# Two transformer layers on one core: signs, stripe loads, layernorm pieces and accumulation steps placed anew

## The chip, the cores and the metric

One core of one Trainium2 chip. The metric is device time in microseconds (us) of one execution of the whole program. The median of the kernel before is taken over 3 runs.

## The reference

Two post-norm layers over x of 4 batches x 512 tokens x 512 features, float32. What is computed, cut to what matters:

```python
def attn(x, Wqkv, bqkv, Wo, bo):               # one head, d = 128
    q, k, v = split(x @ Wqkv + bqkv)
    return softmax(q @ k.T / sqrt(d)) @ v @ Wo + bo

def bitlinear(x, w, scale):                    # ternary weights
    thr = mean(abs(w)) * 0.7
    return x @ (sign(w) * (abs(w) > thr) * scale).T

def ffn0(x):                                   # hidden width 2048
    return bitlinear(silu(bitlinear(x, gate_w)) * bitlinear(x, up_w), down_w)

def ffn1(x):                                   # hidden width 1376
    dq = nf4 quantize and dequantize of w1, w2, w3, blocks of 64, absmax scaling
    return (silu(x @ dq1.T) * (x @ dq2.T)) @ dq3.T

x = layernorm(x + attn0(x)); x = layernorm(x + ffn0(x))
x = layernorm(x + attn1(x)); x = layernorm(x + ffn1(x))
```

## The kernel before, in words

The five engines each have their own instruction stream, written out by hand in the order in which they run, and semaphores tie them. There are four stages: attention of layer 0 over four batches, the first FFN (FFN0) in 64 tiles (16 hidden tiles of 128 for each of 4 batches, tile n = 16 b + j), attention of layer 1, and the second FFN (FFN1) in 44 tiles.

**TensorE (PE).** In `attention(l)` each batch b has scores, the QKV projection of batch b+1, the transposes of the probabilities (L893), the product with V (L901) and the output projection (L924). `sums(b)` (L905) adds up the absolute values of one ternary matrix. After the last QKV come `gate_up(l, 0)` and `gate_up(l, 1)`, the first two FFN tiles. In `ffn0` (L1055) tile n is gate (8 matmuls, L963), up (8 matmuls, L972) and `down0(n - 2)` (8 matmuls, L1037). The gate waits until the product of tile n-2 is in SBUF (`f.h >= n - 1`). `t_groups(0, n, 0)` puts transposes between gate and up, `t_groups(0, n, 1)` behind up. A group of kind "w" transposes four (or three) 128x128 blocks of a dequantized weight stripe of layer 1 (L1014), a group of kind "x" four blocks of a normalized batch (L928). All groups use one PSUM bank, and each waits until VectorE has read the group before (`t_lo`, `t_free` L1002). Group 2 of stripes 1 and 2 also holds a product with `mdiag` and waits for `v_mdiag >= s + 1` (L1017).

**Where groups stand.** `T_PLAN` (L103) puts the three groups of stripe s at tiles `DONE_AT[s] + 4`, +5, +6 (place 0), and the four of x number i at the tiles from `X_AT` (L101), place 1. x number 1 to 3 are batches 1 to 3 of FFN0, 4 to 6 batches 0 to 2 of layer 1's attention, 9 to 11 batches 1 to 3 of FFN1. An x group waits for the normalization with that number (`ln`).

**The NF4 steps.** Beside FFN0 ten stripes of layer 1's FFN weights (128x1408) are quantized and dequantized, 8 steps a stripe. `CUM0` (L78) says how many of the 80 steps are done by tile n: 19 of the 61 tiles from 3 on have two steps, spread evenly, the others one. One step is a `height` on ScalarE (L650 or L641, with a `whole` ahead of it on ScalarE, L633, or on GpSimd, L507) and an accumulation on VectorE (`steps` L1281: L1293, the first of a stripe L1291). `FIRST_AT` and `DONE_AT` follow from CUM0 and place GpSimd's `norm` (L483, two tiles ahead of a stripe's first step) and `dequant` (L492, one tile behind its last).

**VectorE (DVE)** has in tile n: the w group's residual (L1270), `silu_up` (L1278), one step, the x group's residual (L1255), the second step if there is one, and then what is due: at j == 4 of batches 1 to 3 the layernorm of FFN0's output (four `bn_stats` L1190, four aggregations, ten small operations of `rsqrt`), which first waits until GpSimd has added all four tiles of x (`ff[0].xb`); at tiles in MAX_AT a block maximum (`absmax` L1305); at 9 and 17 the row scales; at 19 the maximum of layer 1's QKV weights (`wqkv1_max` L1349) and with it `max_diag(2)` (L1144), which is the third `v_mdiag`.

**ScalarE (ACT)** has `sum_abs` and `ternary` (the sign of a rounded chunk, L570) of the 12 chunks of the ternary weights in the attention stage, between the exps and copies, and in a tile silu (L663), groups' copies (L624, L610), steps, `hi0` (L671) and at j 6 and 7 `normalize` (L605). `a_tern` counts the signs: FFN0's first gate waits for 8, its first down for 12. **GpSimd (POOL)** has `lo0` (L480), the quantizer's part, and at j == 2 and 3 of the next batch `add_x` (L525) of two tiles each. **SyncE (SP)** issues the loads in order: after 8 signs the seven stripes for the block maxima (`amx`, in the space of raw chunks 3 to 7), after the first maximum `amx[0]` again, after 12 signs the first two stripes for the steps (`nraw`, in the space of chunks 8 and 9).

Of the kernel before, what the change touches and what calls it, by code (L numbers as in the profile page):

```python
# [75 lines left out]

STRIPES0 = 10
CUM0 = [max(0, NQ * STRIPES0 * (n - 2) // (N0 - 3)) for n in range(N0)]  # L78
CUM1 = [NQ * STRIPES0 + min(2 * NQ, max(0, 2 * NQ * (n - 3) // 12)) for n in range(N1)]

# [20 lines left out]
X_AT = [(0, 3, 1), (0, 9, 2), (0, 28, 3), (0, 24, 4), (0, 40, 5), (0, 56, 6), (1, 2, 9), (1, 6, 10), (1, 13, 11)]  # L101
# [9 lines left out]
MAX_AT = {2: 0, 4: 1, 6: 2, 8: 3, 10: 7, 12: 4, 14: 5, 16: 6}  # L111
MAX3_AT = {34: 0, 38: 1, 42: 2, 46: 3}
RC_COUNT = {s: i + 1 for i, s in enumerate(list(MAX_AT.values()) + [NSTR + c for c in MAX3_AT.values()])}
# [6 lines left out]
def build(nc, io):  # L120
    ctx = ExitStack()
    with ctx:
# [244 lines left out]
        def _(sp):  # L367
# [45 lines left out]
            for s in range(7):  # L413
                sp.dma_start(amx[s], io["w12n"][s]).then_inc(s_amx[s], 16)
            sp.wait_ge(v_am, 1)
            sp.dma_start(amx[0], io["w12n"][7]).then_inc(s_amx[0], 16)
# [4 lines left out]
            sp.wait_ge(a_tern, NCH)  # L421
            load_stripe(0)
            load_stripe(1)
            sp.wait_ge(at[0].y_rd, B * TT)
# [30 lines left out]
        def _(pool):  # L455
# [71 lines left out]
            for n in range(N0):  # L527
# [4 lines left out]
                if b >= 1 and j == 2:  # L532
                    add_x(b - 1, (0, 1))
                if b >= 1 and j == 3:
                    add_x(b - 1, (2, 3))
# [21 lines left out]
        def _(act):  # L557
# [155 lines left out]
            sum_abs(9)  # L713
            q_evac(0, 3)
            ternary(2)
            ternary(3)
            ternary(4)
            pt_copy(0, 2)
            x_hi(at[0], 0)
            o_evac(0, 2)  # L720
            normalize(1, 1, range(TT))
            exps(0, 3)
            ternary(5)
            ternary(6)
            ternary(7)
# [23 lines left out]
            for n in range(2, N0):  # L749
# [8 lines left out]
                if j in (6, 7):  # L758
                    normalize(3 + b, B - 1 if b == 0 else b - 1, (0, 1) if j == 6 else (2, 3))
# [350 lines left out]
        def _(dve):  # L1110
# [487 lines left out]
```

## Time and profile before

| | us |
|---|---|
| median of 3 runs (lowest to highest) | 959.57 (959.42 to 964.65) |
| the profiled execution, its time | 959.99 |
| the profiled execution, its span in the trace | 958.2 |
| PE busy | 900.9 (94%) |
| DVE busy | 532.1 (56%) |
| ACT busy | 491.3 (51%) |
| POOL busy | 377.7 (39%) |

Matmuls are pipelined and a busy PE is not PE at its peak: a group of eight 128x512 matmuls is shown with 1.89 us, but the next group starts 1.73 us after it. "[3.79 <-DVE big L1270]" at the end of a timeline row says that the engine sat idle for 3.79 us before the row, until DVE's instruction of line 1270 released it. The tile numbers in the text are counted from the groups of the PE timeline and the plan in the code. Line numbers in rows are those of the kernel before.

### The profile page before, as it was taken

Reading aid. Unit: us, or ns where it says so; the run is one execution under the profiler, and the core shown is the slowest. Engines: PE = TensorE matmul, PEld = TensorE weight load, DVE = VectorE, ACT = ScalarE, POOL = GpSimd, SP = SyncE. Lnnn points to the kernel's source line nnn. Section 1 sums busy time; section 2 is a strip of 40 time slices with the busy share of each in tenths; the row PEclk is TensorE's granted clock in tenths of the full one; section 3 lists DMA queues with packets and bytes.
Section 4 is the critical chain, followed back from the end, with each engine's and each line's share of the span. In section 5 each row is a group of like instructions: output and inputs, shape, how many; then the busy total and the mean of one; then the engine's idle time right before and its main releaser. Section 6 shows DMA issues by size and latency. Waiting matters only on the chain.

```text
span 958.2 us, 11475 instructions
## 1 busy us (share of the span) xinstructions
PE 900.9 (94%) x4260; PEld 442.7 (46%) x4260; DVE 532.1 (56%) x861; ACT 491.3 (51%) x638; POOL 377.7 (39%) x235
## 2 busy tenths in 40 slices
PE   8998869899899979999899999999999999999996
PEld 4555434444344434444445555545444444444442
DVE  1487546878776967786654665855621411231145
ACT  4577647666678756775863344578730123022110
POOL 0564324657765674567564520246430021012000
PEclk9999889999999989999999999999999999999999
DMA  9940530001100201101001000000000001000101
GB/s 354 417 178 0 212 113 1 32 30 34 31 31 1 91 1 61 61 1 31 30 1 32 1 1 1 0 1 1 1 1 1 1 1 45 1 0 1 44 35 54
DMA packets 9991, 46.23 MB, mean 48 GB/s; under 512 B 1488, under 2 KB 2256, under 8 KB 7120
## 3 DMA queue, kind: packets, MB, share of 16 engines
q1 hardware_dynamic: 9360, 44.46, 12.2%
q10 hardware_dynamic: 576, 1.05, 0.3%
q8 instruction: 34, 0.56, 0.2%
q14 instruction: 21, 0.17, 0.1%
HBM read 41.31 MB, written 4.19 MB: 47 GB/s over the span
## 4 chain that ended last, share of the span: by engine, by line
PE 57%; issue 11%; POOL 11%; DVE 10%; ACT 5%; DMA 3%; SPq 2%; DVEq 2%; ACTq 0%; POOLq 0%
PE bank L972 14%; PE bank L963 14%; PE bank L1090 12%; POOL attn L480 4%; PE bank L849 4%; PE bank L1037 3%; POOL attn L507 3%; DVE big L1293 2%; PE bank L924 2%; DMA sc_bc<-dsc_in 2%; PE bank L882 2%; PE bank L901 2%; PE bank L928 2%; POOL x_nat L525 2%; POOL big L499 2%
## 5 line engine op out<-in xcount | busy, mean ns | idle before, releaser
L963 PE MATMUL bank<-x_reg,big 128*128 128x512 f16 x1040 | 244.1, 381 | 7.7 <-issue 5.9
L972 PE MATMUL bank<-x_reg,big 128*128 128x512 f16 x1040 | 246.4, 384 | 0.0
L480 POOL TENSOR_TENSOR attn<-sring,attn 128x512 f16<-128x512 f32 x64 | 111.5, 1741 | 158.8 <-ACT attn L671 158.8
L1278 DVE SCALAR_TENSOR_TENSOR sring<-bank,u_sc,sring 128x512 f32<-128x512 f32 x108 | 80.3, 744 | 155.5 <-PE bank L972 146.6
L963 PEld LDWEIGHTS bank<-x_reg,big 128*128 128x128 fp8e4 (+1 forms) x1040 | 102.2, 98 | 131.8 <-issue 12.6
L972 PEld LDWEIGHTS bank<-x_reg,big 128*128 128x128 fp8e4 (+1 forms) x1040 | 102.9, 99 | 119.4 <-issue 5.1
L663 ACT ACTIVATE sring<-bank,g_sc 128x512 f32<-128x512 f32 x108 | 73.5, 680 | 129.7 <-PE bank L963 125.6
L1037 PE MATMUL bank<-big,attn 128*128 128x512 fp8e4 x512 | 125.0, 389 | 2.5 <-issue 1.7
L549 POOL TENSOR_TENSOR attn<-sring,attn 128x512 f16<-128x512 f32 x24 | 30.1, 1255 | 159.6 <-ACT attn L687 159.6
L1293 DVE TENSOR_TENSOR big<-big 128x1408 f32<-128x1408 f32 x36 | 69.5, 1930 | 32.9 <-ACT big L650 32.5
L1037 PEld LDWEIGHTS bank<-big,attn 128*128 128x128 f16 x512 | 50.9, 100 | 61.0 <-issue 7.6
L1293 DVE TENSOR_TENSOR big<-big,attn 128x1408 f32<-128x1408 f32 x40 | 74.6, 1865 | 3.0 <-ACT attn L650 2.8
L633 ACT ACTIVATE attn<-big 128x1408 uint8<-128x1408 f32 x48 | 65.7, 1369 | 8.8 <-POOL big L490 8.8
L605 ACT ACTIVATE x_nat<-x_nat,nv 128x512 f32<-128x512 f32 x60 | 44.2, 801 | 48.9 <-DVE nv L1186 48.9
L671 ACT ACTIVATE attn<-sring 128x512 f16<-128x512 f32 x64 | 40.0, 625 | 52.1 <-DVE sring L1278 51.9
L1090 PE MATMUL bank<-big,attn 128*128 128x512 f16 (+1 forms) x288 | 63.8, 379 | 0.0
L507 POOL TENSOR_SCALAR attn<-big 128x1408 uint8<-128x1408 f32 x36 | 60.7, 1687 | 3.0
L650 ACT ACTIVATE big<-attn 128x1408 f32<-128x1408 uint8 x36 | 49.4, 1372 | 19.6 <-POOL attn L507 19.6
L464 POOL TENSOR_TENSOR x_nat<-x_nat,w_reg 128x512 f32<-128x512 f32 x32 | 39.5, 1270 | 47.6 <-DMA x_nat<-x_nat_in 33.0
L849 PE MATMUL bank<-x_reg,w_reg 128*128 128x512 f16 (+1 forms) x160 | 51.8, 480 | 6.8 <-DMA x_reg<-x_T_in 4.5
L650 ACT ACTIVATE attn<-attn 128x1408 f32<-128x1408 uint8 x40 | 54.8, 1369 | 0.0
L1501 DVE TENSOR_TENSOR attn<-bank,sc_bc 128x512 f32<-128x512 f32 x16 | 11.1, 692 | 74.8 <-PE bank L1090 74.8
(144 smaller groups left out, 1072.4 us busy)
## 6 DMA issues: line engine op xcount, KB each, us to landing
big<-w_in SPq DMA_DIRECT2D x24, 704.0 KB, 4.3
big<-gate_T_in SPq DMA_DIRECT2D x4, 1024.0 KB, 11.4
big<-up_T_in SPq DMA_DIRECT2D x4, 1024.0 KB, 21.7
x_nat<-x_nat_in SPq DMA_DIRECT2D x4, 1024.0 KB, 22.4
big<-down_T_in SPq DMA_DIRECT2D x4, 1024.0 KB, 20.0
x_reg<-x_T_in SPq DMA_DIRECT2D x3, 1024.0 KB, 19.7
out<-x_nat SPq DMA_DIRECT2D x3, 1024.0 KB, 4.3
x_reg<-x_T_in ACTq DMA_DIRECT2D x4, 256.0 KB, 5.6
```

The lines of the kernel that those rows point to most:

```text
L480: pool.tensor_tensor(lring[:, n % 4, :], sring[:, n % 2, :], hring[:, n % 4, :], ALU.subtract).then_inc(ff[0].lo, 1)
L507: pool.tensor_scalar(t_pool[tile_of(m)[0]], nraw[s % 2], scale, offset, ALU.mult, ALU.add).then_inc(nf.tp, 1)
L633: act.activation(t_act[tile_of(m)[0]], nraw[s % 2], ACT.Relu, scale=scale, bias=offset).then_inc(nf.ta, 1)
L650: act.activation(rise[phase][m % 2], t, ACT.Relu, scale=factor, bias=both).then_inc(nf.rel, 1)
L663: act.activation(sring[:, n % 2, :], gate_ps(n)[:, :], ACT.Silu, scale=sc).then_inc(f.silu, 1)
L849: m = pe.matmul(X[part][:, :], w[:, kt, part * D:(part + 1) * D], x[:, kt, :], start=(i == 0), stop=(i == last))
L963: m = pe.matmul(gate_ps(n)[:, :], w, x, start=(i == 0), stop=(i == len(ops[0]) - 1))
L972: m = pe.matmul(up_ps(n)[:, :], w, x, start=(i == 0), stop=(i == len(ops[1]) - 1))
L1037: m = pe.matmul(Y[t][:, :], ring[:, n % 4, t * P:(t + 1) * P], td[:, j, :], start=(j == 0 and part == 0), stop=(j == NT0 - 1 and part == 1))
L1090: m = pe.matmul(Y[t][:, :], hp[0:rows, t * P:(t + 1) * P], wp[0:rows, j, :], start=(j == 0 and part == 0), stop=(j == NT1 - 1 and part == 2))
L1278: STT(out=sring[:, n % 2, :], in0=up_ps(n)[:, :], scalar=sc, in1=sring[:, n % 2, :], op0=ALU.mult, op1=ALU.mult).then_inc(f.h, 1)
L1293: TTo(acc, acc, rise[phase][m % 2], ALU.subtract if pair(q)[4] < 0 else ALU.add).then_inc(nf.stt, 1)
```

## The change

VectorE in the attention of layer 0: `ffn0_scales` moves from batch 0 to batch 1, `down_sum(10)` stays in batch 1, `down_sum(11)` moves up in batch 2, and the block maximum of stripe 0 moves from tile 2 to batch 3. The other maxima come two tiles earlier or stay. ScalarE's signs come earlier. SyncE loads `nraw` 0 and 1 after 10 signs and ahead of `amx` 4 to 6. The layernorm of FFN0 stands in three pieces at j 4, 5 and 6 and its normalization at j 8 and 9; GpSimd adds one tile of x in each of j 2 to 5. CUM0 keeps one step per tile with a second one in 19 tiles: 5, 7, 9, 11, 13, 15, 19, 24, 26, 28, 30, 35, 40, 42, 44, 46, 51, 56, 58. So `DONE_AT` of the stripes 0 to 9 becomes 8, 13, 19, 26, 31, 38, 44, 50, 56, 63 (before 9, 15, 21, 27, 33, 39, 45, 51, 57, 63). x groups start at other tiles. `wqkv1_max` with `max_diag(2)` moves from tile 19 to 24. In layer 1's attention `rsqrt` stands ahead of `k_evac`.

```diff
 STRIPES0 = 10
-CUM0 = [max(0, NQ * STRIPES0 * (n - 2) // (N0 - 3)) for n in range(N0)]
+TWO_STEPS = ([n for n in range(5, NT0, 2)] + [NT0 * b + j for b in range(1, B) for j in (3, 8, 10, 12, 14)])[:NQ * STRIPES0 - (N0 - 3)]
+CUM0 = [sum(1 + (i in TWO_STEPS) for i in range(3, n + 1)) for n in range(N0)]
...
-X_AT = [(0, 3, 1), (0, 9, 2), (0, 28, 3), (0, 24, 4), (0, 40, 5), (0, 56, 6), (1, 2, 9), (1, 6, 10), (1, 13, 11)]
+X_AT = [(0, 3, 1), (0, 9, 2), (0, 20, 3), (0, 27, 4), (0, 43, 5), (0, 59, 6), (1, 3, 9), (1, 7, 10), (1, 13, 11)]
...
-MAX_AT = {2: 0, 4: 1, 6: 2, 8: 3, 10: 7, 12: 4, 14: 5, 16: 6}
+MAX_AT = {2: 1, 4: 2, 6: 3, 8: 7, 10: 4, 12: 5, 14: 6}
...
             sp.wait_ge(a_tern, 8)
-            for s in range(7):
+            for s in range(4):
                 sp.dma_start(amx[s], io["w12n"][s]).then_inc(s_amx[s], 16)
...
+            sp.wait_ge(a_tern, 10)
+            load_stripe(0)
+            load_stripe(1)
+            for s in range(4, 7):
+                sp.dma_start(amx[s], io["w12n"][s]).then_inc(s_amx[s], 16)
             sp.wait_ge(v_am, 1)
             sp.dma_start(amx[0], io["w12n"][7]).then_inc(s_amx[0], 16)
...
-            sp.wait_ge(a_tern, NCH)
-            load_stripe(0)
-            load_stripe(1)
...
-                if b >= 1 and j == 2:
-                    add_x(b - 1, (0, 1))
-                if b >= 1 and j == 3:
-                    add_x(b - 1, (2, 3))
+                if b >= 1 and 2 <= j < 2 + TT:
+                    add_x(b - 1, (j - 2,))
...
             sum_abs(9)
+            ternary(2)
             q_evac(0, 3)
-            ternary(2)
             ternary(3)
             ternary(4)
+            ternary(5)
             pt_copy(0, 2)
             x_hi(at[0], 0)
+            ternary(6)
             o_evac(0, 2)
             normalize(1, 1, range(TT))
+            ternary(7)
             exps(0, 3)
-            ternary(5)
-            ternary(6)
-            ternary(7)
+            ternary(8)
             pt_copy(0, 3)
             act.wait_ge(v_sc0, 1)
             silu(0, 0)
-            ternary(8)
+            ternary(9)
             o_evac(0, 3)
             hi0(0)
             silu(0, 1)
+            ternary(10)
+            hi0(1)
+            ternary(11)
             normalize(2, 2, range(TT))
-            hi0(1)
-            ternary(9)
-            ternary(10)
-            ternary(11)
...
-                if j in (6, 7):
-                    normalize(3 + b, B - 1 if b == 0 else b - 1, (0, 1) if j == 6 else (2, 3))
+                if j in (8, 9):
+                    normalize(3 + b, B - 1 if b == 0 else b - 1, (0, 1) if j == 8 else (2, 3))
...
+                if b == 2:
+                    down_sum(11)
                 if b + 1 < B:
                     k_evac(0, b + 1)
...
                     pt_copy(0, b)
+                    absmax(0)
                     silu_up(0, 0)
                     rsqrt(b - 1, slice(0, TT)).then_inc(ln_st, 1)
                 if b == 2:
                     x_lo(at[0], 0)
-                if b in (1, 2):
-                    down_sum(9 + b)
+                if b == 1:
+                    ffn0_scales()
+                    down_sum(10)
                 if b < 3:
                     threshold(b)
-                if b == 0:
-                    ffn0_scales()
...
                 if b >= 1 and j == 4:
+                    dve.wait_ge(ff[0].xb, 4 * b - 2)
+                    wait(dve, ln, 4 * (2 + b))
+                    ln_stats(3 + b, b - 1, (0, 1))
+                if b >= 1 and j == 5:
                     dve.wait_ge(ff[0].xb, 4 * b)
-                    layernorm(3 + b, b - 1)
+                    ln_stats(3 + b, b - 1, (2, 3))
+                if b >= 1 and j == 6:
+                    rsqrt(3 + b, slice(0, TT)).then_inc(ln_st, 1)
                 if n in MAX_AT:
                     absmax(MAX_AT[n])
-                if n == 9:
+                if n == 7:
                     w12_scales(0)
...
-                if n == 17:
+                if n == 16:
                     w12_scales(1)
-                if n == 19:
+                if n == 24:
                     wqkv1_max()
                     max_diag(2, fac[:, 4:5])
...
                 if b + 1 < B:
-                    k_evac(1, b + 1)
                     if b:
                         rsqrt(6 + b, slice(0, TT)).then_inc(ln_st, 1)
+                    k_evac(1, b + 1)
```

## Rows read from the trace of the kernel before

**Rows 1.** The page, part 1: busy time of PE.
```profile
PE 900.9 (94%) x4260; PEld 442.7 (46%) x4260; DVE 532.1 (56%) x861; ACT 491.3 (51%) x638; POOL 377.7 (39%) x235
```
**Rows 2.** Windows, FFN0 tiles 2 to 63: us, busy (xcount) by engine, clock, DMA.
```profile
117.28:505.01 387.73, 355.58 (x1677) 168.78 (x1676) 277.66 (x345) 267.79 (x311) 226.05 (x123) 0.97 0.10 34
```
**Rows 3.** Timeline of PE, the last tile of FFN0: start, duration, what.
```profile
499.83 1.89 PE L963 MATMUL bank<-x_reg,big 128*128 128x512 f16 x8
...
505.01 5.34 PE L849 MATMUL bank<-x_reg,w_reg 128*128 128x512 f16 x24
```
**Rows 4.** Timeline of PE, attention of layer 0 and the first FFN0 tiles.
```profile
45.11 1.10 PE L849 MATMUL bank<-x_reg,w_reg 128*128 128x512 f32 x2 [1.65 <-ACT attn L582]
...
86.16 0.35 PE L910 MATMUL bank<-asum,ones 128*128 128x4 f32 x2 [0.74 <-DVE asum L1126]
...
99.57 3.57 PE L963 MATMUL bank<-x_reg,big 128*128 128x512 f16 x8 [5.85 <-issue]
...
122.59 1.89 PE L1037 MATMUL bank<-big,attn 128*128 128x512 fp8e4 x8 [1.70 <-issue]
...
140.16 1.12 PE L928 MATMUL bank<-idf,x_nat 128*128 128x128 f32 x4 [6.62 <-DVE x_reg L1255]
141.07 3.62 PE L1037 MATMUL bank<-big,attn 128*128 128x512 fp8e4 x8
```
**Rows 5.** Timeline of ACT, the last three signs.
```profile
117.00 5.49 ACT L570 ACTIVATE big<-big 128x2048 fp8e4<-128x2048 f32 x3
```
**Rows 6.** Timeline of SP's queue, the first two nraw loads.
```profile
126.28 0.91 SPq L419 DMA_DIRECT2D big<-w_in  x2
```
**Rows 7.** Timeline of POOL, the first norm.
```profile
133.17 2.55 POOL L490 TENSOR_TENSOR big<-big,rc 128x1408 f32<-128x1408 f32 x1 [14.85 <-DMA big<-w_in]
```
**Rows 8.** Groups by line, DVE, 117 to 505 us: busy us, mean ns, idle before.
```profile
L1293 DVE TENSOR_TENSOR big<-big,attn 128x1408 f32<-128x1408 f32 x39 | 72.3, 1853 | 2.9 <-ACT attn L650 2.7
L1293 DVE TENSOR_TENSOR big<-big 128x1408 f32<-128x1408 f32 x29 | 58.1, 2004 | 28.0 <-ACT big L650 27.7
```
**Rows 9.** Timeline of DVE, tile 19, a tile with two steps and wqkv1_max.
```profile
231.09 0.74 DVE L1278 SCALAR_TENSOR_TENSOR sring<-bank,u_sc,sring 128x512 f32<-128x512 f32 x1
...
239.38 1.75 DVE L1349 TENSOR_REDUCE fac<-big 128x1 f32<-128x1536 f32 x1
241.21 0.73 DVE L1144 TENSOR_SCALAR attn<-idf,fac 128x128 f32<-128x128 f32 x1
```
**Rows 10.** Timeline of PE, tile 21.
```profile
242.59 0.55 PE L1014 MATMUL bank<-idf,big 128*128 128x128 f32 x3 [3.79 <-DVE big L1270]
...
243.20 2.85 PE L972 MATMUL bank<-x_reg,big 128*128 128x512 f16 x8
```
**Rows 11.** Timeline of DVE, tile 36: the layernorm in one block.
```profile
342.57 2.47 DVE L1190 BATCH_NORM_STATS2 stats<-x_nat 128x6 f32<-128x512 f32 x4 [3.50 <-POOL x_nat L525]
...
348.15 0.68 DVE L1270 TENSOR_TENSOR big<-bank,big 128x512 f16<-128x512 f32 x1
```
**Rows 12.** Timeline of PE, tiles 38, 40, 55 and 56.
```profile
348.89 1.11 PE L1014 MATMUL bank<-idf,big 128*128 128x128 f32 x4 [4.80 <-DVE big L1270]
349.80 3.58 PE L972 MATMUL bank<-x_reg,big 128*128 128x512 f16 x8
...
366.34 0.63 PE L928 MATMUL bank<-idf,x_nat 128*128 128x128 f32 x4 [2.28 <-ACT x_nat L605]
366.80 3.56 PE L1037 MATMUL bank<-big,attn 128*128 128x512 fp8e4 x8
...
448.87 1.90 PE L963 MATMUL bank<-x_reg,big 128*128 128x512 f16 x8 [1.84 <-DVE sring L1278]
...
459.31 1.11 PE L1014 MATMUL bank<-idf,big 128*128 128x128 f32 x4 [2.93 <-DVE big L1270]
460.22 2.99 PE L972 MATMUL bank<-x_reg,big 128*128 128x512 f16 x8
464.89 0.66 PE L928 MATMUL bank<-idf,x_nat 128*128 128x128 f32 x4 [1.68 <-DVE big L1270]
```
**Rows 13.** Timeline of DVE, attention of layer 1, k_evac.
```profile
545.86 0.81 DVE L1210 TENSOR_SCALAR attn<-bank,fac,bcol 128x512 f32<-128x512 f32 x1 [1.34 <-PE bank L849]
```
**Rows 14.** Timeline of PE, attention of layer 1, transposes of x.
```profile
551.93 1.97 PE L928 MATMUL bank<-idf,x_nat 128*128 128x128 f32 x16 [1.68 <-ACT x_nat L605]
```

More of the change, by code:

```diff
@@ L77 @@
 STRIPES0 = 10
-CUM0 = [max(0, NQ * STRIPES0 * (n - 2) // (N0 - 3)) for n in range(N0)]
+TWO_STEPS = ([n for n in range(5, NT0, 2)] + [NT0 * b + j for b in range(1, B) for j in (3, 8, 10, 12, 14)])[:NQ * STRIPES0 - (N0 - 3)]
+CUM0 = [sum(1 + (i in TWO_STEPS) for i in range(3, n + 1)) for n in range(N0)]
 CUM1 = [NQ * STRIPES0 + min(2 * NQ, max(0, 2 * NQ * (n - 3) // 12)) for n in range(N1)]
+assert CUM0[-1] == NQ * STRIPES0
 def steps_at(phase, n):
@@ L109 @@
 T_FIRST1 = next(i for i, g in enumerate(T_PLAN) if g[0] == 1)
-MAX_AT = {2: 0, 4: 1, 6: 2, 8: 3, 10: 7, 12: 4, 14: 5, 16: 6}
+MAX_AT = {2: 1, 4: 2, 6: 3, 8: 7, 10: 4, 12: 5, 14: 6}
 MAX3_AT = {34: 0, 38: 1, 42: 2, 46: 3}
-RC_COUNT = {s: i + 1 for i, s in enumerate(list(MAX_AT.values()) + [NSTR + c for c in MAX3_AT.values()])}
+RC_COUNT = {s: i + 1 for i, s in enumerate([0] + list(MAX_AT.values()) + [NSTR + c for c in MAX3_AT.values()])}
 def groups_at(phase, n, place):
@@ L412, in _, with load_stripe @@
             sp.wait_ge(a_tern, 8)
-            for s in range(7):
+            for s in range(4):
+                sp.dma_start(amx[s], io["w12n"][s]).then_inc(s_amx[s], 16)
+            def load_stripe(s):
+                sp.dma_start(nraw[s % 2], io["w12n"][s] if s < NSTR else w3_src(s - NSTR)).then_inc(s_nraw[s % 2], 16)
+            sp.wait_ge(a_tern, 10)
+            load_stripe(0)
+            load_stripe(1)
+            for s in range(4, 7):
                 sp.dma_start(amx[s], io["w12n"][s]).then_inc(s_amx[s], 16)
@@ L416, in _ @@
             sp.dma_start(amx[0], io["w12n"][7]).then_inc(s_amx[0], 16)
-            def load_stripe(s):
-                sp.dma_start(nraw[s % 2], io["w12n"][s] if s < NSTR else w3_src(s - NSTR)).then_inc(s_nraw[s % 2], 16)
-            sp.wait_ge(a_tern, NCH)
-            load_stripe(0)
-            load_stripe(1)
             sp.wait_ge(at[0].y_rd, B * TT)
```

## The prediction, made before the changed kernel was run

> **What bounds the kernel now.** I read the page's busy times first: PE is busy 94% of the span, no other engine 60% [rows 1]. So the time is PE's work plus PE's gaps, and an edit counts only by the gap that it closes or opens. Next the windows: the FFN0 tiles 2 to 63 take 387.7 us [rows 2]. What they would take without gaps comes from an undisturbed tile: from the last gate to the first matmul of the next stage is 5.18 us [rows 3]. 62 tiles are 321.2 us. The 24 w groups have 88 transposes and the 24 x groups 96. Sixteen of them are shown with 1.97 us [rows 14]; less the 0.16 by which a shown group overlaps the next (1.89 against 5.18 / 3) they are 0.11 each, 20.8 for 184, and the four mdiag products 0.4. That is 342.4 us. So some 45 us of FFN0 are gaps and what follows them. Then the timeline of PE, row by row, says where they lie and who ended them. FFN1 has no gap worth a term, and nothing there is forecast to move.
>
> A gap costs more than its idle time: after the longer ones PE runs at the lower of its two clocks (1.2 instead of 2.4 GHz). Eight matmuls that start 1.73 us apart from the next eight are shown with 1.89 us, after a gap with 3.57 to 3.62 us [rows 4, 12]. I take idle time plus that excess.
>
> **The change part by part.**
>
> *Signs.* FFN0's first gate waits 5.85 us for the eighth sign and runs its eight matmuls in 3.57 us [rows 4]: 5.85 + 1.68 = 7.5, with the half-cold up behind it 8.0. A sign takes 1.83 us [rows 5]. In the new order sign 2 stands in the idle time ahead of q_evac, 6 in that ahead of o_evac, 7 behind the normalization and ahead of the exps, so the eighth is done at about 90.6 us by the old clock, three ahead of the end of the output projection that precedes the gate (93.7). The gap goes whole: 8.0. What could be late next is VectorE's absmax(0), put ahead of silu_up(0, 0): 2.1 us, done by about 103, and tile 2's gate, which needs that product, comes at 109. The first down waits 1.70 us for the twelfth sign [rows 4]; it now ends some 3 us ahead of it: 1.7.
>
> *VectorE in attention 0.* ffn0_scales waited for a late DMA and so held the maxima of batch 1; PE's QKV then waited 1.65 us for the exp. down_sum(11) held sums(2) for 0.74 us [rows 4]. Both go: 2.4. The cost is 1 to 3 us of ffn0_scales ahead of threshold(1) and the maxima of batch 2, whose exps were some 5 us early for the QKV; nothing.
>
> *Stripes.* In tile 4 PE waits 6.62 us for VectorE [rows 4], which waits for ScalarE, which waits for the first norm, which starts at 133.17 when its stripe has landed [rows 7]; the load was issued at 126.28, behind the twelfth sign and amx[0] [rows 6]. With the half-speed matmuls behind (0.5 + 1.7 + 0.2) this is 9.0. Now the load is issued after the tenth sign, at about 103, lands 4 to 7 us later (the old distance was 6.9), and norm follows lo0(1) at about 109. The first step needs it at about 118. All 9.0 go. amx 4 to 6 are first read at tile 10: covered.
>
> *Steps.* The count is the same, 80. In tiles 4 to 12 there are 13 instead of 12, a block maximum each second tile as before, and the tiles come closer, since the gaps ahead of them are gone. VectorE's work in tiles 4 to 16 by my sum is 5.1 us a tile (silu_up 0.75, step 1.9, group 0.7, absmax 2.1), against PE's 5.5. In the trace of before the same tiles already lose about 4 us to late x_lo. I take 1.5 us more loss; the bounds are 4 less, if the earlier start helps, and 7 more. The mean step is 1.85 to 2.0 us [rows 8], though undisturbed ones take 1.62.
>
> The same rows show a dependence on GpSimd: the 68 L1293 operations took 130.4 us, 20 more than 68 times 1.62, and the long ones lie beside GpSimd's [rows 8]. The Trainium skill (Trainium Architecture — The Big Picture, "What this means for kernel authors") says that the port pair which VectorE and GpSimd share is taken by an exclusive lock and not split. By the rows the sum keeps its 1.5; by that rule the paired steps would run like tile 19's, which is the third rival below with its 971.
>
> *wqkv1_max.* In tile 21 PE waits 3.79 us and then runs slowly [rows 10]: 3.79 + 1.0 + 0.8 = 5.6. The cause is VectorE's tile 19: from its silu_up at 231.09 to the end of max_diag(2) at 241.96 are 10.9 us, for two steps, a wait for ScalarE, wqkv1_max (1.75) and max_diag [rows 9]. Moved to tile 24, the stall at 21 goes. But tile 24 has two steps as well, and stripe 2's third group now stands at tile 19 + 6 = 25, between gate and up, and waits for the third v_mdiag, which is exactly that max_diag(2). PE reaches this wait 1.7 (down) + 1.7 (gate) + 0.3 after the up of tile 24. VectorE needs at least 0.9 + 1.7 + 1.7 + 1.8 + 0.4 = 6.5 us after that up, and 12 with the waits of tile 19. So a new stall takes the old one's place: 2.7 at least, 8.4 at most. I take 4.6 and 1.4 for the slow clock: 6.0. Net −0.4.
>
> *Layernorm in pieces.* At tile 36 VectorE waits 3.50 us for GpSimd's add and then is bound for 5.6 us, until 348.15 [rows 11]; PE's w group of tile 38 waits 4.80 us for it and the up behind it takes 3.58 [rows 12]: with the cold transposes 7.0. At tiles 55 and 56 the same gives 1.84, then 2.93 + 0.5 + 1.1 + 1.68 [rows 12]: 8.0. Now GpSimd adds one tile of x a tile, the first piece needs two, the second the fourth, which GpSimd adds in the same tile (j 5). There VectorE still waits 1 to 3 us, and at tile 37, where norm(6) of 2.55 us stands ahead of that add, about 5. But no piece is longer than 2.4 us behind it, and no group that needs VectorE at once follows in 38 to 41. PE's slack on the product is about 7 us. I leave 1.5 of the 7.0 and 1.0 of the 8.0: gain 12.5. The bounds are 0 and 8 left.
>
> *x groups.* In tile 40 the x group waits 2.28 us for normalize and the down runs in 3.56 [rows 12]: 4.0; in tile 24 the same without the cold clock, 1.8 (its row, 1.59, repeats this pattern). Normalize moves to j 8 and 9, the groups to 27, 43 and 59, with one tile more between. Both gaps go. Against it, tiles 40 to 47 now have 12 steps instead of 10 or 11, so VectorE has 5.0 us a tile: I leave 1.5. Gain 4.3. x 3 at 20 to 23 meets w groups at 23 and 24, as x 4 did at 25 to 27: equal.
>
> *rsqrt ahead of k_evac.* In layer 1's attention k_evac starts after 1.34 us of idle time [rows 13], rsqrt (2.3 us) follows, then normalize (2.9), then PE's transposes of x, 1.68 us idle and 1.84 behind the end of the transposes ahead of them [rows 14]. In the new order rsqrt starts 2.0 us earlier; this occurs twice: 3.6. k_evac comes 1 us later, 10 us ahead of its scores.
>
> *Sum.* 8.0 + 1.7 + 2.4 + 9.0 − 1.5 − 0.4 + 12.5 + 4.3 + 3.6 = 39.6. Against the profiled execution's 959.99 (span 958.2 and 1.8 around it) that is 920.4; the median of the runs is 0.4 lower: 920.0.
>
> **The rivals.** *First: VectorE becomes the bound and the FFN0 stalls form anew.* With pieces, maxima and paired steps in a denser schedule, whatever stands first in a tile is late. For it: VectorE, busy 277.7 of 387.7 us [rows 2], would be at 78% of 356, and single tiles at over 95%. Against: a tile's lateness up to some 6 us costs nothing while no group follows at once. Then the terms −1.5, −0.4, 12.5 and 4.3 are worth nothing together: 920 + 15 = 935. *Second: the new waits are covered too.* If max_diag comes at its lower bound (3.3 gained), tiles 4 to 16 gain 4 instead of losing 1.5, and the 4.0 us that I leave vanish: 920 − 13 = 907. *Third: slower.* The two-step tiles stand every second tile in 5 to 15, 24 to 30 and 40 to 46, so VectorE's ring with ScalarE and GpSimd can't catch up between them. The place is those 17 tiles with a neighbour; two PE tiles have 11.0 us. Tile 19's VectorE work without wqkv1_max and max_diag is 10.9 − 2.6 = 8.3 us [rows 9]; with 5.7 for the one-step tile beside it a pair takes 14.0 and costs 3.0 us: 17 times that is 51, and the time is 971. It decides from 2.3 us a pair on. Against it: 19 two-step tiles are in the trace of before too, and most cost PE nothing. *Fourth: no change.* If the first sign gap only moves to another wait of the same length, as the tenth sign's DMA being behind four amx loads and the first norm staying late, 17 us come back, with the first rival's 15 the time is 952.
>
> **How the numbers follow.** The forecast has 0.60, the first rival 0.20, the second 0.10, the third 0.04, the fourth 0.06. The likeliest is 920. The range takes in the second rival nearly whole and the first with some room: 906 to 940. A measurement of this kernel can tell about 1%, that is 950 to 969 counts as the same: faster 0.91, same 0.05, slower 0.04.
>
> **What would show each step right or wrong.** Right: the first gate follows the output projection without a gap; the first norm starts by 112; no wait above 1 us in tiles 2 to 4; a PE wait of 3 to 8 us in tile 25 ahead of L1014 or the product with mdiag, at about 230 us; no wait on normalize in tiles 27 and 43; the wait ahead of layer 1's transposes of x below 0.3 us; FFN0's tiles 2 to 63 in about 363 us. Wrong: gaps of 1 to 2 us in most two-step tiles, which would make VectorE's rate the bound; or a layernorm piece that still holds a w group at 38, 55 or 56 for over 3 us.

## The result, and the profile after

The changed kernel takes 949.56 us (948.85 to 950.74 in 4 runs) against 959.59: ratio 0.9884, 95% interval 0.985 to 0.9918. So it is faster, by 1.2% by that ratio and 10.0 us between the medians. 920.0 was forecast, with 906 to 940 as the range: the time is 9.6 us outside it. The profiled span is 947.8 us, 10.4 less than before.

The page of the changed kernel, part 1, and two windows, FFN0's tiles 2 to 63 and tiles 18 to 22 (columns as in [rows 2]):

```profile
PE 900.6 (95%) x4260; PEld 444.6 (47%) x4260; DVE 536.3 (57%) x861; ACT 492.4 (52%) x638; POOL 376.4 (40%) x235
```
```profile
107.01:493.84 386.83, 356.12 (x1678) 170.21 (x1677) 284.35 (x344) 268.08 (x314) 224.25 (x124) 0.96 0.10 35
210.25:233.29 23.04, 22.77 (x113) 10.98 (x111) 15.27 (x16) 16.03 (x18) 22.68 (x12) 1.00 0.10 32
```

PE's work is the same [rows 1]. FFN0's tile 2 starts at 107.0 instead of 117.3, 10.3 us earlier. But FFN0 itself takes 386.8 us against 387.7 [rows 2], though the two gaps at its start (1.9 and 8.9 us) are gone. The second window is the place to keep in mind: for 23 us GpSimd (the fifth pair of columns, 22.68 busy) has no gap. Some 5.5 us of this are GpSimd operations that took longer than their shortest in the same trace; the last section shows why. The timeline of PE shows what went and what came:

```profile
91.48 1.89 PE L967 MATMUL bank<-x_reg,big 128*128 128x512 f16 x8
...
238.18 1.11 PE L1018 MATMUL bank<-idf,big 128*128 128x128 f32 x4 [4.99 <-DVE x_reg L1259]
239.09 3.55 PE L976 MATMUL bank<-x_reg,big 128*128 128x512 f16 x8
...
258.41 0.80 PE L1022 MATMUL bank<-attn,ones 128*128 128x128 f32 x2 [5.94 <-DVE attn L1148]
259.00 3.62 PE L976 MATMUL bank<-x_reg,big 128*128 128x512 f16 x8
...
374.68 1.11 PE L932 MATMUL bank<-idf,x_nat 128*128 128x128 f32 x4 [7.67 <-DVE big L1274]
375.58 3.57 PE L1041 MATMUL bank<-big,attn 128*128 128x512 fp8e4 x8
...
443.55 0.89 PE L1018 MATMUL bank<-idf,big 128*128 128x128 f32 x4 [2.41 <-DVE big L1274]
444.23 3.38 PE L976 MATMUL bank<-x_reg,big 128*128 128x512 f16 x8
...
538.92 1.91 PE L932 MATMUL bank<-idf,x_nat 128*128 128x128 f32 x16
...
648.27 0.81 PE L932 MATMUL bank<-idf,x_nat 128*128 128x128 f32 x4 [2.70 <-DVE sc_bc L1265]
648.87 4.32 PE L967 MATMUL bank<-x_reg,big 128*128 128x512 f16 x12
```

The first gate (91.48) has no idle time in front and takes 1.89 us, as at the higher clock, and the transposes in layer 1's attention (538.92) wait for nothing; both answer to [rows 4, 14]. New are the waits of tiles 23, 25, 43, 55 and of FFN1's tile 10. To count them, I take for each tile the distance between the starts of two gates, less 5.18 us [rows 3] and 0.108 for each transpose. What is left is the tile's excess (idle time and slow matmuls). The rows of the table are put to the parts of the change by where they stand; the experiments test that:

| FFN0 tiles | before | after | forecast change | measured change |
|---|---|---|---|---|
| 2 and 4: signs and stripes | 10.8 | 0 | −10.7 | −10.8 |
| 10 to 12 | 3.5 | 7.4 | +1.5 | +3.9 |
| 21 before, 25 after: wqkv1_max | 5.7 | 8.4 | +0.4 | +2.7 |
| 38, 54, 56 before; 22, 23, 40, 41, 55 after: layernorm | 15.7 | 16.0 | −12.5 | +0.3 |
| 24, 40 before; 43, 60 after: x groups | 5.9 | 11.1 | −4.3 | +5.2 |
| the others | 3.8 | 1.7 | 0 | −2.1 |

Outside FFN0: attention of layer 0 −10.3 (forecast −10.4), attention of layer 1 −3.8 (−3.6), and FFN1 +4.6 (0).

### The profile page after: what moved, and what is told of

Read it like the earlier page. It is cut to its first block, busy times and chain, and to the rows that moved or that the text cites. A ratio compares the mean times of both kernels' runs of the same rounds, so it can differ in the third digit from the quotient of the medians.

```text
span 947.8 us, 11481 instructions
## 1 busy us (share of the span) xinstructions
PE 900.6 (95%) x4260; PEld 444.6 (47%) x4260; DVE 536.3 (57%) x861; ACT 492.4 (52%) x638; POOL 376.4 (40%) x235
## 4 chain that ended last, share of the span: by engine, by line
PE 64%; DVE 10%; POOL 9%; ACT 7%; issue 6%; DVEq 3%; DMA 0%; ACTq 0%; POOLq 0%
PE bank L976 15%; PE bank L967 14%; PE bank L1094 12%; PE bank L853 5%; PE bank L1041 4%; DVE big L1297 3%; POOL attn L486 3%; PE bank L865 3%; PE bank L886 3%; PE bank L905 3%; PE bank L928 3%; POOL attn L513 2%; POOL x_nat L531 2%; PE bank L932 2%; DVEq L1298 2%
## 5 line engine op out<-in xcount | busy, mean ns | idle before, releaser
L486 POOL TENSOR_TENSOR attn<-sring,attn 128x512 f16<-128x512 f32 x64 | 108.3, 1691 | 164.6 <-ACT attn L675 164.5
L553 POOL TENSOR_TENSOR attn<-sring,attn 128x512 f16<-128x512 f32 x24 | 30.1, 1254 | 160.0 <-ACT attn L691 160.0
L1297 DVE TENSOR_TENSOR big<-big 128x1408 f32<-128x1408 f32 x36 | 69.6, 1933 | 29.3 <-ACT big L654 29.0
L1297 DVE TENSOR_TENSOR big<-big,attn 128x1408 f32<-128x1408 f32 x40 | 76.2, 1906 | 2.9 <-ACT attn L654 2.7
L513 POOL TENSOR_SCALAR attn<-big 128x1408 uint8<-128x1408 f32 x36 | 60.6, 1684 | 3.0
L1513 DVE TENSOR_TENSOR attn<-bank,sc_bc 128x512 f32<-128x512 f32 x16 | 11.1, 692 | 74.9 <-PE bank L1094 74.9
```

What stands on the lines that cost most here:

```text
L486: pool.tensor_tensor(lring[:, n % 4, :], sring[:, n % 2, :], hring[:, n % 4, :], ALU.subtract).then_inc(ff[0].lo, 1)
L513: pool.tensor_scalar(t_pool[tile_of(m)[0]], nraw[s % 2], scale, offset, ALU.mult, ALU.add).then_inc(nf.tp, 1)
L1297: TTo(acc, acc, rise[phase][m % 2], ALU.subtract if pair(q)[4] < 0 else ALU.add).then_inc(nf.stt, 1)
```

## The experiments

Times are medians of 4 runs. The kernel before was timed beside each set and gave medians of 959.6 to 961.1, once 963.9 (960.31 to 965.76, with x 3 and 4 moved, the layernorm in one block and the last two combined versions). I compare the times themselves, to about 1 us; for that one set the ratios would put the kernel some 3 us lower, and there the traces have to agree. "Changed kernel" is the one with the whole change. The excess of a single tile is less certain than a sum: tile 11 has 1.2 us in the changed kernel and 4.4 in the run with adds in pairs, whose code is the same up to there, but tiles 10 to 12 have 7.4 in both. "Theory A" and the other letters are those of the expectation just above each result.

**The parts of the change alone.** Attention of layer 0 alone, on the kernel before (signs, SyncE's order, VectorE's part, as in the change's diff):

> The kernel before with the edits of layer 0's attention stage alone: signs, SyncE's order, ffn0_scales, down_sum(11) and absmax(0). FFN0 keeps its steps, groups and layernorm. Theory A: the 10.3 us up to tile 2, the 1.7 at the first down and the 8.9 of tile 4 go and stay gone: 19 to 21 us less than before, 939.5 to 941. Theory B: FFN0's engines are behind by the same work, so the head start is given back in tiles 5 to 20: 8 to 12 us less, 948 to 952.

Measured: 939.03, ratio 0.9776 (0.9746 to 0.9807). Theory A, with half a us to spare. Its window over tiles 2 to 63:

```profile
107.50:484.15 376.65, 352.83 (x1678) 168.23 (x1677) 275.70 (x343) 265.99 (x313) 225.41 (x123) 0.98 0.10 35
```

376.65 instead of 387.73, and every later excess stands where it stood before, to 0.1 us (21: 5.7, 38: 7.1, 40: 4.1, 56: 6.6). The head start is not given back. A part of the change is thus 10 us faster than the whole.

The same with rsqrt ahead of k_evac in layer 1's attention:

```diff
-                    k_evac(1, b + 1)
                     if b:
                         rsqrt(6 + b, slice(0, TT)).then_inc(ln_st, 1)
+                    k_evac(1, b + 1)
```

> The kernel before with the edits of layer 0's attention stage (as in the run of that part alone) and rsqrt ahead of k_evac in layer 1's attention. The parts add up if they touch different waits: 939.0 less 3.6 to 3.8, 935 to 936, with no other tile of FFN0 or FFN1 changed. If rsqrt's gain was already in the other part or is given back behind it: 938 to 939.

Measured: 935.24, ratio 0.9738 (0.9723 to 0.9753). The parts add up: 3.8 more. FFN0's code is the same as in the run before, and FFN0 takes 376.8 us; single tiles differ (40: 2.1 instead of 4.1, 56: 8.1 instead of 6.6).

Pieces, adds, normalize and x groups alone, on the kernel before:

```diff
+X_AT = [(0, 3, 1), (0, 9, 2), (0, 20, 3), (0, 27, 4), (0, 43, 5), (0, 59, 6), (1, 2, 9), (1, 6, 10), (1, 13, 11)]
...
+                if b >= 1 and 2 <= j < 2 + TT:
+                    add_x(b - 1, (j - 2,))
...
+                if j in (8, 9):
```

> The kernel before with the layernorm in three pieces, GpSimd's adds one a tile, normalize at j 8 and 9 and x numbers 3 to 6 at 20, 27, 43 and 59; steps, signs and maxima as before. Theory A: tile 38's 7.1, tile 40's 4.1, tile 24's 1.8 and the 8.6 of tiles 54 and 56 go, and the second piece's wait for GpSimd costs up to 7 in tile 23 again: 10 to 16 us less than before, 944 to 950. Theory B: within 4 us of before, 956 to 961, the waits in other tiles.

Measured: 968.37, ratio 1.0085 (1.0053 to 1.0117). Neither theory: slower than before. Tile 20 loses 8.6 us (x number 3 stands behind w group 1 there, behind wqkv1_max of tile 19), 39 and 40 6.3, 43 and 45 10.5, 56 7.8.

The changed kernel with the steps spread evenly:

```diff
-CUM0 = [sum(1 + (i in TWO_STEPS) for i in range(3, n + 1)) for n in range(N0)]
+CUM0 = [max(0, NQ * STRIPES0 * (n - 2) // (N0 - 3)) for n in range(N0)]
```

> The changed kernel with the kernel before's CUM0, so the second steps are spread evenly (every third or fourth tile) and the stripes are done at 9, 15, 21 and so on. Theory A (the pairing of two steps with groups, maxima and weight maximum in the tiles 24, 26 and 40 to 44 makes the new stalls): the waits of tiles 25 and 43 (8.4 and 10.0 us) mostly go, since two-step tiles no longer stand there: 930 to 940. Theory B (the rate of the other engines is the bound): the 45 us of gaps in FFN0 stay within 5: 945 to 950.

Measured: 945.51, which is theory B's figure. Tile 25 is free, but 43 keeps 6.7, 18 gets 5.8 and 56 gets 7.8. Net of these new waits the even spread is worth 4 us. That the rate of the other engines is the bound does not follow: the last of the combined versions excludes it.

**Single edits on the changed kernel.**

```diff
-                if n == 24:
+                if n == 18:
                     wqkv1_max()
```

> The changed kernel, with wqkv1_max and max_diag(2) at tile 18 instead of 24. Theory A: PE's 5.9 us wait in tile 25 goes with the slow matmuls behind it, 8.5 us in all, and tile 18, with one step, pays at most 2 of them back: 941 to 943.5. Theory B: VectorE does the same work, so the wait comes back in tiles 19 to 26: at most 3 us less, 946 to 950.

Measured: 942.61. About 7 us less; tile 25's excess is 0 and no other tile changed by more than 1 us. Theory A here.

```diff
-(1, 3, 9), (1, 7, 10)
+(1, 2, 9), (1, 6, 10)
```

> The changed kernel with x numbers 9 and 10 at FFN1's tiles 2 and 6 again instead of 3 and 7, so that x number 10's last group no longer stands in tile 10 behind the group of rows. If that placement is what FFN1 lost (the trace shows 2.7 us of waiting on sc_bc and 4.6 us more in FFN1 than before): 4 to 5 us less, 944.5 to 946. If the 4.6 us come from elsewhere in FFN1, as from tile 2's w3 group behind VectorE: less than 1 us, 949 to 950.

Measured: 944.52, 5 us less. Moving number 10 one tile later had put its last group into tile 10, behind the group of rows in the same PSUM bank.

```diff
-                if b >= 1 and j == 5:
+                if b >= 1 and j == 6:
                     dve.wait_ge(ff[0].xb, 4 * b)
...
-                if b >= 1 and j == 6:
+                if b >= 1 and j == 7:
                     rsqrt(3 + b, slice(0, TT)).then_inc(ln_st, 1)
```

> The changed kernel, with the second layernorm piece at j 6 instead of 5 and rsqrt at j 7 instead of 6, so that VectorE no longer waits for an add that GpSimd makes in the same tile. Theory A (each FFN0 stall has its own local cause, and goes with it): the 5.0 us wait of PE in tile 23 and the 2.4 us wait in tile 55 go with their slow matmuls, and a part of the 4 us in tiles 39 to 41: 8 to 14 us less than the changed kernel, 936 to 942. Theory B (VectorE, ScalarE and GpSimd together are the bound in FFN0, and a stall that is removed forms again in the next dense tile): at most 3 us less, 946 to 950.

Measured: 946.67, some 3 us less. Tile 23 keeps 4.3 of its 7.3 and 55 goes, but 58 gets 3.8. Theory B's figure.

```diff
-(0, 43, 5)
+(0, 45, 5)
```

> The changed kernel, with x number 5's groups at tiles 45 to 48 instead of 43 to 46. Theory A: PE's 7.7 us wait in tile 43 is only for the residual of the w group that stands in the same tile behind tile 42's two steps and block maximum; without an x group there it goes, 10.0 us with the slow matmuls, and the same residual is then wanted one tile later by the last w group, with 1 to 4 us left: 941 to 944. Theory B: at most 3 us less, 946 to 950.

Measured: 949.79, no gain, as theory B had it. Tile 43's 10.0 us became 6.1 in 44 and 2.6 in 48, and tile 60 went from 1.1 to 4.0. The three together:

> The three edits together. Theory A: the gains add up, 22 to 32 us less than the changed kernel: 918 to 928. Theory B: they do not, at most 8 us less, 942 or more, and the 45 us of gaps in FFN0 stay at 37 or more.

Measured: 938.33. 11 us less, close to the sum of the three (7 + 3 + 0), and neither theory's figure: the maximum's gain stays, the other waits form again.

```diff
-MAX3_AT = {34: 0, 38: 1, 42: 2, 46: 3}
+MAX3_AT = {34: 0, 38: 1, 41: 2, 46: 3}
```

> The changed kernel with the third block maximum of w3 at tile 41 instead of 42, nothing else. If tile 43's 10.0 us come from that maximum (1.6 and up to 2.4 for its inverse) standing behind the two steps of tile 42 and ahead of the residual that tile 43's x group waits for: 4 to 8 us less, 941.5 to 945.5. If the two steps and the w group alone do it: at most 2 us less, 947.5 or more.

Measured: 946.48 (943.82 to 948.27), a gain of 3 us, between the 4 to 8 and the 2 at most of the two expectations. In its trace tile 43's 10.0 are 4.9, with 1.5 in 44. So a third to a half of tile 43's excess is this block maximum.

**What holds tiles 20 to 23.** GpSimd's adds two a tile again, pieces kept:

```diff
-                if b >= 1 and 2 <= j < 2 + TT:
-                    add_x(b - 1, (j - 2,))
+                if b >= 1 and j == 2:
+                    add_x(b - 1, (0, 1))
+                if b >= 1 and j == 3:
+                    add_x(b - 1, (2, 3))
```

> The changed kernel with GpSimd's adds of x two a tile at j 2 and 3 as before, the layernorm still in three pieces. Theory A (the second piece's wait for an add of the same tile, 3.8 to 4.3 us in the trace, makes the stalls of tiles 23 and 55): these 7.3 and 4.3 us go, and nothing new comes, as the piece itself stays where it is: 9 to 12 us less, 938 to 941. Theory B2 (the piece's own 1.5 us behind a full tile is enough, the wait only fills time that VectorE would lack anyway): at most 4 us less, 945.5 or more.

Measured: 944.75, some 5 us less, nearer to theory B2. Tiles 40, 41 and 55 are free (60 gets 3.8 instead of 1.1), but 23 keeps 6.0 us. Theory A fell there, and the traces say why. The changed kernel, timeline of VectorE from the second piece in tile 21 to x number 3's residual in tile 22; then the run with pairs, VectorE, ScalarE and GpSimd:

```profile
233.29 1.29 DVE L1194 BATCH_NORM_STATS2 stats<-x_nat 128x6 f32<-128x512 f32 x2 [4.27 <-POOL x_nat L531]
...
237.43 0.69 DVE L1259 SCALAR_TENSOR_TENSOR x_reg<-bank,x_reg 128x512 f16<-128x512 f32 x1
```
```profile
234.77 1.62 DVE L1299 TENSOR_TENSOR big<-big 128x1408 f32<-128x1408 f32 x1 [4.38 <-ACT big L656]
236.49 0.69 DVE L1261 SCALAR_TENSOR_TENSOR x_reg<-bank,x_reg 128x512 f16<-128x512 f32 x1
```
```profile
233.36 1.38 ACT L656 ACTIVATE big<-attn 128x1408 f32<-128x1408 uint8 x1 [3.11 <-POOL attn L513]
```
```profile
228.16 2.54 POOL L505 TENSOR_TENSOR big<-big,am 128x1408 f32<-128x1408 f32 x1
230.67 1.15 POOL L486 TENSOR_TENSOR attn<-sring,attn 128x512 f16<-128x512 f32 x1
231.90 1.36 POOL L513 TENSOR_SCALAR attn<-big 128x1408 uint8<-128x1408 f32 x1
```

With the layernorm piece out of the way VectorE waits as long for its step: for ScalarE's height (L656), which waits for GpSimd's whole (L513), which stands behind dequant (L505) and lo0 in a queue without a gap. The x residual (L1261) that PE wants is behind either wait. The layernorm in one block again, with pairs:

```diff
                 if b >= 1 and j == 4:
-                    dve.wait_ge(ff[0].xb, 4 * b - 2)
-                    wait(dve, ln, 4 * (2 + b))
-                    ln_stats(3 + b, b - 1, (0, 1))
-                if b >= 1 and j == 5:
                     dve.wait_ge(ff[0].xb, 4 * b)
-                    ln_stats(3 + b, b - 1, (2, 3))
-                if b >= 1 and j == 6:
-                    rsqrt(3 + b, slice(0, TT)).then_inc(ln_st, 1)
+                    layernorm(3 + b, b - 1)
```

> The changed kernel with layernorm in one block at j 4 and adds two a tile, as in the kernel before; normalize stays at j 8 and 9. My prediction put the pieces at 12.5 us: then this is 960 to 964. Theory C: the pieces are worth what the block would hold of the groups behind it, and in the changed order w groups stand at 23, 35 to 37 and 54 to 56, so some 0 to 6 us slower than the run with adds in pairs (944.75): 945 to 951.

Measured: 946.32, ratio 0.9813 (0.9781 to 0.9845), and with pieces (and the adds in pairs too) 944.75, 0.9841 (0.9826 to 0.9856). The intervals overlap, by the times and the traces the block is some 2 us slower, by the ratios it is the faster one: in the changed order the pieces are worth nothing that can be told. The x groups elsewhere:

```diff
-(0, 20, 3), (0, 27, 4)
+(0, 26, 3), (0, 38, 4)
```

> The changed kernel with x number 3's groups at tiles 26 to 29 instead of 20 to 23, and number 4's at 38 to 41 instead of 27 to 30, where no w group stands beside them. Theory C (a PE wait is made where a w group follows an x group within one tile, or stands in the same tile, because VectorE reads the first only behind its steps; what delays VectorE there, a GpSimd add, a late whole or a block maximum, sets only its length): tile 23's 7.3 and tile 30's 1.7 go although pieces and adds stay, 6 to 9 us less, 940.5 to 943.5. Theory A2 (the layernorm piece's or GpSimd's delay costs PE in any case, through the next gate or the next w group): at most 3 us less, 946.5 or more, with the wait in tiles 23 to 25.

Measured: 948.85, less than 1 us, and in the traces FFN0's excess is the same to 0.3 us. Theory C fell: VectorE's wait for the add became 5.07 us, and PE waited 3.79 in tile 24 instead of 4.99 in 23. Tile 30 kept its 1.7, 39 got 6.5 with no w group beside it, 40 and 41 fell by 3.4 and 43 by 2.8. So I took most of the adds' time away; x then lacks the sum in 448 of 512 columns, and the kernel's result is of no use:

```diff
-                    pool.tensor_tensor(x_tile(b, t), x_tile(b, t), xs[b][:, t * H:(t + 1) * H], ALU.add).then_inc(ff[0].xb, 1)
+                    pool.tensor_tensor(x_tile(b, t)[:, 0:64], x_tile(b, t)[:, 0:64], xs[b][:, t * H:t * H + 64], ALU.add).then_inc(ff[0].xb, 1)
```

> The changed kernel with GpSimd's adds of FFN0's output made on 64 of the 512 columns of each tile; the rest of that addition is left out, so x lacks it in 448 columns. All waits, steps and pieces stay. Theory D (in tiles 18 to 23, and again in 34 to 40 and 50 to 55, GpSimd is without a gap: norm or dequant, lo0, the wholes and the four adds; its lateness reaches PE through the layernorm piece or through ScalarE's height, whichever stands first): tile 23's 7.3, the 4.0 of tiles 40 and 41 and tile 55's 4.3 go but for 2, 10 to 14 us less, 935.5 to 939.5; tiles 25 (8.4) and 43 (10.0) stay. Theory E (VectorE's own work in these tiles is the cause): at most 4 us less, 945.5 or more.

Measured: 941.79, some 8 us less, nearer to theory D than to E, and short of D's figure. Tiles 25 (8.2) and 43 (11.0) stayed, 23 fell from 7.3 to 3.0, 40 and 41 from 4.0 to 1.2, 55 from 4.3 to 0.7. VectorE's wait for the add is 2.38 us and PE's 1.64:

```profile
230.25 1.29 DVE L1194 BATCH_NORM_STATS2 stats<-x_nat 128x6 f32<-128x512 f32 x2 [2.38 <-POOL x_nat L531]
```
```profile
235.12 0.66 PE L1018 MATMUL bank<-idf,big 128*128 128x128 f32 x4 [1.64 <-DVE x_reg L1259]
```

In tile 23 the adds' time on GpSimd is thus the larger part of the cause; 40, 41 and 55 had gone with the adds in pairs as well. Narrow adds also leave less for VectorE and GpSimd to wait for in each other (last section), and this run does not tell the two apart. What remains of tile 23 is not resolved.

**Combined versions.** On the attention parts, with only statistics at j 5, rsqrt at j 6, normalize at j 7 and 8, x groups at 24, 28, 46 and 58, wqkv1_max at 18, a block maximum at 36:

```diff
+(0, 24, 3), (0, 28, 4), (0, 46, 5), (0, 58, 6)
...
+                if b >= 1 and j == 5:
+                    dve.wait_ge(ff[0].xb, 4 * b)
+                    layernorm_stats(3 + b, b - 1)
+                if b >= 1 and j == 6:
+                    rsqrt(3 + b, slice(0, TT)).then_inc(ln_st, 1)
```

> As the run of both attention parts, and in FFN0 only what makes no new same-tile wait: layernorm's statistics at j 5, behind all adds, rsqrt at j 6, normalize at j 7 and 8; x numbers 3, 4, 5, 6 at 24, 28, 46, 58; wqkv1_max at 18; the second block maximum of w3 at 36; steps as before. Theory A: of the waits at 21 (5.7), 24 (1.8), 38 (7.1), 40 (4.1), 54 and 56 (8.6) at least 15 us go beyond the 935.5: 912 to 921. Theory B: they form again in the two-step tiles 22, 38 and 54: 930 to 936.

Measured: 941.97, 7 us slower than without these edits, which neither theory had. Tiles 24 and 25 have 10.1 us of excess, 49 and 50 7.7, 56 5.6, 39 4.3. Its profiled execution was its fastest, 938.28, so this list is 4 us short of the median. The changed kernel with the found waits mended (the edits above for adds, maximum, x 5, x 9 and 10, and MAX3_AT = {34: 0, 36: 1, 41: 2, 46: 3}):

> The changed kernel with its steps kept and the waits found so far mended: adds in pairs, wqkv1_max at 18, x number 5 at 45, x numbers 9 and 10 at 2 and 6, block maxima of w3 at 36 and 41. Theory A: 4.6 (FFN1) and 8 (maximum) are measured, 9 to 12 for the adds and 3 to 8 for tile 43 to 45: 949.6 less 25 to 32, 918 to 925. Theory B: 4.6 and 8 only, 934 to 938.

Measured: 929.15, between the theories; tile 23 still has 7.1. Then x 3 and 4 at 26 and 38:

> The mended kernel (929.2) with the same two moves. Theory C: tile 23's 7.1 and tile 30's 2.0 go, 6 to 9 us less, 920 to 923. Theory A2: 926 to 930.

Measured: 925.98, 3 us less, theory A2's figure. But here the move did what it did not do with the adds one a tile: tile 23's 7.1 became 0 and 24 got 3.1, though VectorE still waits as long, with the row of tile 22:

```profile
235.18 1.62 DVE L1299 TENSOR_TENSOR big<-big 128x1408 f32<-128x1408 f32 x1 [4.93 <-ACT big L656]
```

And x 2, 5 and 6:

```diff
-(0, 9, 2), (0, 26, 3), (0, 38, 4), (0, 45, 5), (0, 59, 6)
+(0, 7, 2), (0, 26, 3), (0, 38, 4), (0, 50, 5), (0, 60, 6)
```

> As the run before, and x numbers 2, 5 and 6 at 7, 50 and 60, so that number 2 ends ahead of w0's groups. Theory C: of the 7.4 us in tiles 10 to 12, the 6.0 in 46 to 48 and the 4.1 in 60 at least half goes: 911 to 917. If tiles 7 to 12 are held by VectorE's rate (work of 5.1 us a tile), the first 7.4 stay and come in other tiles: 917 to 922.

Measured: 922.21, ratio 0.9573 (0.9547 to 0.9599), the fastest: 27 us ahead of the changed kernel. It is at the upper end of the second expectation (917 to 922), and above theory C's 911 to 917: tiles 9 to 12 have 4.3 us of excess instead of 7.4, but tile 18 has 2.6 instead of 0.3. So most of the excess of this first part came back in another tile, and whether placement or VectorE's rate makes them is open. Its window over tiles 2 to 63:

```profile
106.66:471.16 364.50, 346.89 (x1678) 166.70 (x1677) 289.58 (x343) 267.82 (x314) 231.78 (x124) 1.00 0.11 37
```

VectorE is busy 289.6 of 364.5 us, 79%, with 22 us less in FFN0 than the changed kernel. With the same work in FFN0 it shows that no engine's rate bounds FFN0 at 386.8 us.

## Why the prediction was wrong

*Right, by its own steps.* The signs, the first down and the stripes: forecast 8.0 + 1.7 + 9.0, with 2.4 for VectorE's part. The attention part alone gave 20.7 us against 21.1. The eighth sign is no longer waited for (first gate at 91.48), and the first norm starts at 107.10, where about 109 was forecast. rsqrt: 3.6 forecast, 3.8 measured. These are waits on a chain with slack behind it, and what was late next was worked out for each.

*wqkv1_max: the mechanism and the place were right, the size was low.* The wait in tile 25 for max_diag(2) was forecast at 4.6 us of idle time and measured at 5.94; with the slow matmuls 8.4 against 6.0. (It stands at 258 us and not at about 230: the prediction had the tile right and its time wrong.) The VectorE rows of tile 24 and the GpSimd row beside them:

```profile
254.52 1.75 DVE L1353 TENSOR_REDUCE fac<-big 128x1 f32<-128x1536 f32 x1
256.35 2.00 DVE L1148 TENSOR_SCALAR attn<-idf,fac 128x128 f32<-128x128 f32 x1
```
```profile
255.73 2.54 POOL L496 TENSOR_TENSOR big<-big,rc 128x1408 f32<-128x1408 f32 x1
```

max_diag took 2.00 us where I had 0.4 (0.73 in [rows 9]), and ended at 258.35, as GpSimd's norm did (258.27).

*The step "Layernorm in pieces" failed.* It read VectorE's 3.50 us wait [rows 11] as a cost of the block's form and forecast 12.5 us; 0 came. It priced the second piece's wait (1 to 3 us; 4.27 in tile 21's piece) and then let slack on the product absorb it. In tiles 22 and 23 an x group of number 3 is followed at once by a w group, which waits until VectorE has read the x group; I had called that placement equal to the old one at 25 to 27. And the wait is a sign of GpSimd's queue: with the adds in pairs it moved to ScalarE's height, and with the x groups away PE met it at the next w group. VectorE's wait there stayed at 3.7 to 5.1 us in all of these runs and in the one with the piece later, and was 2.38 only with less work on GpSimd. What PE pays for it did depend on order: 4.99 us of idle time in the changed kernel, 4.31 with pairs, 3.79 with the x groups away, 2.71 with the piece later, 2.87 with both pairs and the x groups away, 1.64 with the narrow adds. Dividing the layernorm alone, which is what the step counted on, changed nothing that can be told.

*The step "x groups" failed.* 4.3 us forecast, 5.2 lost. Both waits on normalize went, as forecast. But x number 5 in tile 43 stands behind a w group of the same tile, whose residual is behind tile 42's two steps and block maximum. VectorE, changed kernel:

```profile
367.50 2.33 DVE L1297 TENSOR_TENSOR big<-big,attn 128x1408 f32<-128x1408 f32 x1 [0.16 <-ACT attn L654]
369.92 1.62 DVE L1317 TENSOR_REDUCE am<-big 128x22 f32<-128x1408 f32 x1
371.64 2.08 DVE L1302 TENSOR_SCALAR rc<-am 128x22 f32<-128x22 f32 x1
373.79 0.29 DVE L1304 RECIPROCAL rc<-rc 128x22 f32<-128x22 f32 x1
373.99 0.63 DVE L1274 TENSOR_TENSOR big<-bank,big 128x512 f16<-128x512 f32 x1
```

A tile's average load (5.0 us) said nothing of this order. The block maximum alone is a third to a half of it, and 1.9 us of the maximum's own time is L1302 beside GpSimd (2.08 instead of 0.18).

*"Nothing there is forecast to move" for FFN1 failed.* The move by one tile put the last x group beside the rows group and cost 4.6 us in the trace; moving it back gave 5.

*Steps: the size was low, within its bounds.* In tiles 10 to 12 3.9 us more than before, forecast 1.5, bound 7.

The rivals: the first (FFN0's terms worth nothing, 935) was the nearest in kind and had 0.20, but it stopped at zero, where the FFN0 edits cost some 10 us net. The nearest number was the fourth's, 952, by luck: its late sign and late norm did not come. The second did not come either, as the maximum's wait was near its upper and not its lower bound. The third, 971, had each pair of a two-step tile and its neighbour lose 3.0 us: of the 19 two-step tiles only three have over 1 us of excess (11, 30 and 40, with 1.2, 1.7 and 2.3), and the new waits stand where a group or a diagonal is wanted behind them. The waiting of VectorE and GpSimd for each other, which the prediction sets beside this rival, is in the trace of the changed kernel (last section), though [rows 8], means of a line, cannot show it; it did not come to 3.0 us a pair. The direction, faster by over 1%, was right. The sum of the misses is 2.4 (tiles 10 to 12) + 2.3 (maximum) + 12.8 (layernorm) + 9.5 (x groups) + 4.6 (FFN1) − 2.1 (others) = 29.5, which is to rounding the difference between 949.6 and 920.0.

## What to carry to other kernels

Where several engines feed one in a fixed order, price a move at each tile by what stands ahead of the instruction that is waited for, and not by a tile's average load: one tile later cost 5 us in FFN1, and the weight maximum six tiles earlier gave 7. When an engine waits for another, look whether the other has a gap at all. Here it had none, and dividing or moving the waiting work moved the wait (3.7 to 5.1 us in all orders); giving GpSimd less to do shortened it to 2.4, and the order decided only how much of it reached TensorE. And time a change's parts alone: here one part was worth 21 us and the whole 10.

## What the runs showed of the hardware

VectorE and GpSimd wait for each other's operations to end. In the changed kernel, VectorE and then GpSimd, in TensorE's tiles 20 and 21:

```profile
215.01 2.60 DVE L1297 TENSOR_TENSOR big<-big 128x1408 f32<-128x1408 f32 x1 [1.72 <-ACT big L654]
217.71 2.53 DVE L1297 TENSOR_TENSOR big<-big,attn 128x1408 f32<-128x1408 f32 x1
```
```profile
213.59 2.54 POOL L496 TENSOR_TENSOR big<-big,rc 128x1408 f32<-128x1408 f32 x1
216.10 2.65 POOL L531 TENSOR_TENSOR x_nat<-x_nat,attn 128x512 f32<-128x512 f32 x1
218.71 2.54 POOL L486 TENSOR_TENSOR attn<-sring,attn 128x512 f16<-128x512 f32 x1
```

The shortest of these forms in the same trace are 1.61 (L1297), 1.26 (L531) and 1.14 (L486). Each of the last four, in order of time, ends 1.0 to 1.5 us after the one ahead of it on the other engine has ended, about its own shortest time. So a part of what looks like a full GpSimd queue is waiting: in the window of 23 us some 5.5 of the 22.7 busy.

Short operations pay most. A VectorE TENSOR_SCALAR of 128x128, 0.29 us in the best case of the same trace, took 2.00 us beside a GpSimd operation and ended 0.08 us after it; one of 128x22 (L1302), 0.18 elsewhere, took 2.08 and ended 0.05 us after GpSimd's L496 (371.13, 2.54 us). The TENSOR_REDUCE operations just ahead, which overlap the same GpSimd operations at their ends, kept their 1.75 and 1.62. The Trainium skill (GPSIMD Engine Reference, "Key points") says that GpSimd shares its SBUF interfaces with VectorE, with contention for VectorE instructions in a 2-port mode or with two SBUF inputs. The trace agrees with that for the steps (L1297), which have two inputs. The TENSOR_SCALAR operations read one tensor and waited too, up to the end of GpSimd's operation and not at a slower rate; that would fit the 2-port mode, but no run here tells the mode that they ran in.
